# Macaron block (soft-MoE, SSM mixer, soft-MoE): exact dispatch weights kept in PSUM, set-up of the convolution response dealt out over iterations

**Profiler page.** One profiled execution on the slowest core, in us unless ns is written; L12 is line 12 of the kernel. 1 busy time (PEld: TensorE's weight loads), 2 busy tenths in 40 slices (PEclk: granted clock), 3 DMA queues, 4 the chain that ended last, 5 costly groups with the idle time before them and its releaser, 6 DMA issues.

```text
span 1039.4 us, 24326 instructions
## 1 busy us (share of the span) xinstructions
PE 927.8 (89%) x8853; PEld 834.0 (80%) x8853; DVE 826.6 (80%) x1980; ACT 683.4 (66%) x1130; POOL 555.1 (53%) x629
## 2 busy tenths in 40 slices
PE   2678999999999999999967489999999999999988
PEld 2567888888888889888867378888888888888877
DVE  3878877878887787888644488999999999999973
ACT  4545767767776776777525357777777777777753
POOL 2796545554544555454320566666666666666630
PEclk9889999999999999999989579999999999999999
DMA  8211332332222122212369022322222222222232
GB/s 206 48 21 22 69 70 51 81 81 55 46 40 40 20 41 40 39 22 40 81 171 239 1 41 47 51 50 50 50 44 44 44 50 50 50 50 50 50 52 36
DMA packets 186947, 60.73 MB, mean 58 GB/s; under 512 B 135457, under 2 KB 186785, under 8 KB 186913
## 3 DMA queue, kind: packets, MB, share of 16 engines
q1 hardware_dynamic: 186480, 60.14, 27.8%
q10 hardware_dynamic: 432, 0.13, 0.1%
HBM read 22.31 MB, written 4.39 MB: 26 GB/s over the span
## 4 chain that ended last, share of the span: by engine, by line
PE 33%; issue 30%; DVE 16%; POOL 15%; ACT 3%; POOLq 1%; DMA 1%; DVEq 0%; ACTq 0%
PE bankP L1123 7%; DVE E_dl L975 4%; PE bankS L1113 4%; POOL E_cp L542 4%; PE bankA L1014 3%; POOL xnl L537 3%; POOL mT L606 2%; ACT sTh L668 2%; DVE procl L890 2%; POOL xc L514 2%; PE bankL L320 2%; PE bankL L322 2%; PE bankL L321 2%; POOL xc L591 2%; PE bankS L1214 2%
## 5 line engine op out<-in xcount | busy, mean ns | idle before, releaser
L1123 PE MATMUL bankP<-w2s,hT 128*128 128x128 f32 x2048 | 277.6, 280 | 0.0
L1123 PEld LDWEIGHTS bankP<-w2s,hT 128*128 128x128 f32 x2048 | 250.4, 193 | 0.0
L521 POOL TENSOR_TENSOR scale_x<-floor_var,mhalf 128x2 f32<-128x2 f32 x64 | 44.8, 699 | 216.1 <-DVE floor_var L840 216.0
L975 DVE TENSOR_TENSOR E_dl<-E_d,E_dh 128x512 f16<-128x512 f32 x128 | 151.6, 1224 | 2.8 <-ACT E_d L673 1.8
L544 POOL TENSOR_TENSOR E_cp<-E_c,E_cp 128x1024 f16<-128x1024 f32 x64 | 138.6, 2165 | 5.1
L921 DVE TENSOR_REDUCE rowmax<-bankL 128x2 f32<-128x1024 f32 x64 | 78.4, 1224 | 54.1 <-PE bankL L322 52.0
L664 ACT ACTIVATE E_dh<-bankL 128x512 f16<-128x512 f32 x128 | 69.5, 594 | 75.5 <-PE bankL L1094 74.4
L656 ACT ACTIVATE E_c<-bankL,nrowmax 128x512 f32<-128x512 f32 x128 | 81.0, 684 | 48.4 <-DVE nrowmax L923 47.9
L656 ACT ACT_TABLE_LOAD x61 | 78.3, 1283 | 42.4 <-DVE nrowmax L923 41.7
L933 DVE TENSOR_REDUCE colmax<-bankT 128x4 f32<-128x1024 f32 x64 | 78.4, 1224 | 15.4 <-PE bankT L1086 14.1
L542 POOL CAST E_cp<-E_c 128x1024 f16<-128x1024 f32 x64 | 80.0, 1250 | 10.8 <-ACT E_c L656 10.8
(11 more groups left out here) (306 smaller groups left out, 2636.9 us busy)
## 6 DMA issues: line engine op xcount, KB each, us to landing
toep_early<-resp_dram SPq DMA_DIRECT2D x20, 512.0 KB, 5.1
toep_late<-resp_dram SPq DMA_DIRECT2D x12, 512.0 KB, 6.8
x<-in_L_attn_x SPq DMA_DIRECT2D x8, 512.0 KB, 7.2
out_x<-x SPq DMA_DIRECT2D x32, 128.0 KB, 1.8
E_cT<-E_cp SPq DMA_TRANSPOSE x64, 4.3
raw_w<-in_L_ffn_w SPq DMA_DIRECT2D x2, 256.0 KB, 6.0
raw_se<-in_L_ffn_slot_embeds SPq DMA_DIRECT2D x1, 256.0 KB, 6.0
resp_dram<-raw_w SPq DMA_DIRECT2D x1, 192.0 KB, 2.8
```

Source lines behind the costliest of these rows:

```text
L975: e = dve.tensor_tensor(E_dl[:, t, :], E_d[:, t, :], E_dh[:, t, :], ALU.subtract)
L1123: e = pe.matmul(bankP[:, s * D:(s + 1) * D], hT[:, k, s * P:(s + 1) * P], w2s[:, k, :], start=(k == 0 and s == 0), stop=(k == HT - 1), ski ...
```

**Starting point.**

| | us |
|---|---|
| median of 3 runs (lowest, highest) | 1040.25 (1039.14, 1040.74) |
| the profiled execution | 1041.26 |
| its span | 1039.4 |
| busy: TensorE, VectorE, ScalarE, GpSimd | 927.8, 826.6, 683.4, 555.1 |
| two procl of consecutive iterations in the first half's loop start at | 267.11, 282.16 |
| two slots_n of consecutive iterations in the second half's loop start at | 699.44, 712.75 |
| GpSimd in iteration 0: the three responses | 59.24 to 73.63 |

**Task.**

```python
def ffn(x):                                    # 8 experts x 64 slots = 512 slots, hidden 512
    xn = rms_norm(x, gamma_x); se = rms_norm(slot_embeds, gamma_slot)
    logits   = einsum('bsd,etd->bset', xn, se)
    dispatch = softmax(logits, axis=1)         # over the 256 tokens
    slots    = einsum('bsd,bset->betd', xn, dispatch)
    h        = gelu(slots @ w1, approximate=False)
    processed = h @ w2
    combine  = softmax(logits.reshape(b, s, 512), axis=-1)
    return einsum('bnd,bsn->bsd', processed, combine)

x = x + 0.5 * ffn(layernorm(x))
x = x + mixer(layernorm(x))    # in-projection, causal convolution per channel, gate, out-projection, clip
x = x + 0.5 * ffn(layernorm(x))
# the convolution's response of channel d at lag l: sum over 16 states of exp(l * log A[d, n]) * C * B * dt
```

**Modification.** ScalarE writes the exact exponential back over the logits in bankL instead of into an SBUF tile E_d, and VectorE subtracts E_dh from it there. ScalarE no longer waits for the E_dl of the iteration before; TensorE's next logits wait until E_dl is done (before: until the exact exponential was written). The 16 rows of powers move from ahead of ScalarE's loop to the ends of iterations 1 to 4, four rows each; GpSimd's gains move from iteration -1 to 1, the responses from iterations 0 (three) and 1 (one) to 2, 3, 4 and 5 (one each), the fp16 parts from 2 to 6. The response's store and the early Toeplitz loads come four iterations later, the scaling of outT by the gains becomes a step of its own in iteration 4, and the first loop unrolls four more iterations. Some SBUF tiles change places.

```diff
-        E_d = sb("E_d", [P, TT, SLOTS], F32, ffn)
...
-        FFN1 = dict(first=-3, loop_from=3, loop_to=NB - 3, last=NB + 2)
+        FFN1 = dict(first=-3, loop_from=7, loop_to=NB - 3, last=NB + 2)
...
-                if n == 4:
+                if n == 8:
                     sp.wait_ge(resp_s, 4)
                     sp.dma_start(resp_dram[:, :, :], respp[:, :, :]).then_inc(resp_out, 16)
-                if n == 5:
+                if n == 9:
                     sp.wait_ge(resp_out, 16)
                     sp.wait_ge(mix_set, 1)
-                if 5 <= n < 5 + 2 * EARLY:
-                    load_toeplitz((n - 5) // 2, (n - 5) % 2)
+                    sp.wait_ge(outT_s, 1)
+                if 9 <= n < 9 + 2 * EARLY:
+                    load_toeplitz((n - 9) // 2, (n - 9) % 2)
...
-                if i_is(i, -1):
+                if i_is(i, 1):
                     gains()
-                if i_is(i, 0):
-                    for q in range(3):
-                        response(q)
-                if i_is(i, 1):
-                    response(3)
-                if i_is(i, 2):
+                if type(i) is int and 2 <= i < 6:
+                    response(i - 2)
+                if i_is(i, 6):
                     response_parts()
...
-            for n in range(NS):
-                act.activation(powers[:, n, :], lags[:, :], ACT.Exp, scale=logA[:, n:n + 1]).then_inc(powers_s, 1)
+            def decay_powers(q):
...
+                for n in range(q * NS // 4, (q + 1) * NS // 4):
+                    act.activation(powers[:, n, :], lags[:, :], ACT.Exp, scale=logA[:, n:n + 1]).then_inc(powers_s, 1)
...
                 if has(2):
-                    if has(1):
-                        act.wait_ge(Edl_s, i + (base + 2))
                     for t in range(TT):
-                        act.activation(E_d[:, t, :], bankL[:, t, :], ACT.Exp).then_inc(Ed_s[t], 1)
+                        act.activation(bankL[:, t, :], bankL[:, t, :], ACT.Exp).then_inc(Ed_s[t], 1)
...
                 if has(0):
                     projected(0, i)
+                if type(i) is int and 1 <= i < 5:
+                    decay_powers(i - 1)
...
+            def out_scale():
+
                 dve.wait_ge(cbs_s, 1)
-                dve.tensor_scalar(oscale[:, :], ubound[:, :], cbs[:, 0:1], 0.5, ALU.mult, ALU.mult).then_inc(in_row, 1)
+                link(dve.tensor_scalar(oscale[:, :], ubound[:, :], cbs[:, 0:1], 0.5, ALU.mult, ALU.mult))
+                dve.wait_ge(inT_s, 1)
+                dve.tensor_scalar(outT[:, :], outT[:, :], oscale[:, 0:1], None, ALU.mult).then_inc(outT_s, 1)
...
-                        e = dve.tensor_tensor(E_dl[:, t, :], E_d[:, t, :], E_dh[:, t, :], ALU.subtract)
+                        e = dve.tensor_tensor(E_dl[:, t, :], bankL[:, t, :], E_dh[:, t, :], ALU.subtract)
                     e.then_inc(Edl_s, 1)
...
                 if has(1):
-                    pe.wait_ge(Ed_s[TT - 1], i + (base + 2))
+                    pe.wait_ge(Edl_s, i + (base + 2))
```

More of the change, by code:

```diff
@@ L149, in macaron_kernel @@
         ffn = ExitStack()
-        E_d = sb("E_d", [P, TT, SLOTS], F32, ffn)
         E_dh = sb("E_dh", [P, TT, SLOTS], F16, ffn)
         E_dl = sb("E_dl", [P, TT, SLOTS], F16, ffn)
+        xTh = sb("xTh", [P, SEQ], F32R, ffn)
+        xTl = sb("xTl", [P, SEQ], F32R, ffn)
+        xn = sb("xn", [P, TT, D], F32, ffn)
+        xnl = sb("xnl", [P, 2, TT, D], F16, ffn)
         hT = sb("hT", [P, HT, SLOTS], F32, ffn)
@@ L158, in macaron_kernel @@
         slots_n = sb("slots_n", [P, ST, D], F32, ffn)
-        xTh = sb("xTh", [P, SEQ], F32R, ffn)
-        xTl = sb("xTl", [P, SEQ], F32R, ffn)
         procl = sb("procl", [P, ST, D], F16, ffn)
-        xn = sb("xn", [P, TT, D], F32, ffn)
-        xnl = sb("xnl", [P, 2, TT, D], F16, ffn)
         upd = sb("upd", [P, TT, D], F32, ffn)
@@ L248, in macaron_kernel @@
         ones_s, n2_s, nrm_s, in_row = (sem(n) for n in ("ones_s", "n2_s", "nrm_s", "in_row"))
-        inT_ps, inT_s, bias_s, mix_set = (sem(n) for n in ("inT_ps", "inT_s", "bias_s", "mix_set"))
+        inT_ps, inT_s, outT_s, bias_s, mix_set = (sem(n) for n in ("inT_ps", "inT_s", "outT_s", "bias_s", "mix_set"))
         ssm_exp, logA_s, powers_s, cbs_s = (sem(n) for n in ("ssm_exp", "logA_s", "powers_s", "cbs_s"))
@@ L637, in _ @@
             act.activation(w2sq[:, :, :], raw_w2[:, :, :], ACT.Square).then_inc(wsum_s, 1)
[L639 to L642, removed]
-            for n in range(NS):
-                act.activation(powers[:, n, :], lags[:, :], ACT.Exp, scale=logA[:, n:n + 1]).then_inc(powers_s, 1)
+            def decay_powers(q):
+                if q == 0:
+                    act.wait_ge(logA_s, 1)
+                    act.wait_ge(consts, 7)
+                    act.wait_ge(se_sum, 1)
+                    act.wait_ge(wsum_s, 1)
+                for n in range(q * NS // 4, (q + 1) * NS // 4):
+                    act.activation(powers[:, n, :], lags[:, :], ACT.Exp, scale=logA[:, n:n + 1]).then_inc(powers_s, 1)
             def gelu(base, i, tiles):
@@ L793, in in_scale @@
                 link(dve.tensor_scalar(inw[:, 0, :], inw[:, 0, :], rub[:, 0:1], None, ALU.mult))
-                link(dve.tensor_scalar(bias[:, 0:1], bias[:, 0:1], rub[:, 0:1], None, ALU.mult))
+                dve.tensor_scalar(bias[:, 0:1], bias[:, 0:1], rub[:, 0:1], None, ALU.mult).then_inc(in_row, 1)
+            def out_scale():
                 dve.wait_ge(cbs_s, 1)
-                dve.tensor_scalar(oscale[:, :], ubound[:, :], cbs[:, 0:1], 0.5, ALU.mult, ALU.mult).then_inc(in_row, 1)
+                link(dve.tensor_scalar(oscale[:, :], ubound[:, :], cbs[:, 0:1], 0.5, ALU.mult, ALU.mult))
+                dve.wait_ge(inT_s, 1)
+                dve.tensor_scalar(outT[:, :], outT[:, :], oscale[:, 0:1], None, ALU.mult).then_inc(outT_s, 1)
             def in_parts():
@@ L802, in in_parts @@
                 dve.tensor_copy(inT[:, :], bankT[:, 0, 0:2 * D])
-                dve.tensor_scalar(outT[:, :], bankT[:, 0, 2 * D:3 * D], oscale[:, 0:1], None, ALU.mult)\
-                   .then_inc(inT_s, 1)
+                dve.tensor_copy(outT[:, :], bankT[:, 0, 2 * D:3 * D]).then_inc(inT_s, 1)
             def bias_parts():
@@ L989, in ffn_body @@
                     in_parts()
+                if first and i_is(i, 4):
+                    out_scale()
             steps(dve, lambda i, par, has: ffn_body(0, i, par, has), **FFN1)
```

**Forecast.** VectorE was taken to hold up TensorE in the first half, TensorE to bound the second; 28 us (first half) + 4 (second) + 12 (start) = 44 us, 1040 to 996 us, 8 times in 10 between 983 and 1012 us.

**After the run.** Run time went down by 6.2%.

The changed kernel takes 974.99 us (median of 4 runs, 973.87 to 977.82); the ratio to the kernel before is 0.9378, 95% interval 0.9356 to 0.9399. It is faster by 65 us than the kernel before (1040.39 us, median of 4 runs). The forecast was 996 us and its range began at 983 us: the direction was right, the size too small.

The account below looks back on a forecast made before the run.

Parts of the forecast that it names:

- E_dl's new duration: VectorE, first half: with one operand from PSUM, two E_dl subtractions take about 1.4 us instead of 2.87 us.
- The first half, forecast 28 us: First half's loop: procl comes 1.5 us earlier, covering TensorE's whole wait of 1.1 us an iteration, about 28 us.
- The second half, forecast 4 us: Second half, first iterations included: TensorE is busy 128.76 of 130 us, so little to be had, 4 us.
- The set-up, forecast 12 us: Start: moved powers give 6 us, dealt-out responses some 6 us, moved gains 2 us, less 2 us charged; net 12 us.
- The charge of 2 us for the dealt-out work: Four iterations now carry one response each on GpSimd and 1.6 us of powers on ScalarE: 2 us lost.
- The strongest way to slower: E_dl gains no speed, next logits start later, dealt responses delay tokens 2.5 us in four iterations: about 1050 us; slower 0.03.

**Why the prediction was too small.**

The prediction: 44 us, of which 28 us in the first half and 4 us in the second from a faster E_dl, and 12 us from the dealt-out set-up. By the profiled spans the PSUM weights alone gave 39.3 us in the first half and 17.6 us in the second, and the set-up added to them 9.4 us: 66.3 in all.

**What caused the gain.** VectorE's subtraction E_dl, which makes the low part of the dispatch weights, read two SBUF operands while GpSimd worked in SBUF (in the first half's loop on its split of the combine weights, E_cp), and took 677 to 2635 ns (mean 1224 ns); VectorE comes to xTl and procl, for which TensorE waits, only after it. The two at the same time, in the timeline of GpSimd and VectorE before:

```profile
278.13 2.13 POOL L544 TENSOR_TENSOR E_cp<-E_c,E_cp 128x1024 f16<-128x1024 f32 x1
278.54 2.87 DVE L975 TENSOR_TENSOR E_dl<-E_d,E_dh 128x512 f16<-128x512 f32 x2
```

With one operand in PSUM it takes 675 to 692 ns. With that alone changed (the set-up and the tiles' places as before) the kernel took 984.58 us, 55 of the 65 us. With both operands left in SBUF, but GpSimd's combine split cut to a sixteenth in the first half, the subtraction pair took 1.29 us and the first half's loop 13.82 us an iteration, exactly as in the changed kernel; with the second half left as it was, the kernel took 1000.08 us. So in the first half it is the coincidence with GpSimd's work, not the number of SBUF operands and not ScalarE's dropped wait. In the second half it is shown that the place of the operand does it; that GpSimd is the reason there too rests on the overlap in the trace. The Trainium skill's "GPSIMD Engine Reference" (section "8. Key points") has GpSimd share its SBUF interfaces with VectorE, with contention where a VectorE instruction has two SBUF inputs; by that rule E_dl would be slow only beside GpSimd, and the run with GpSimd held back agrees (1.29 us for the pair, 2.87 us before).

**E_dl's new duration: right.** The prediction took it from procl, the same form with one PSUM operand: about 1.4 us for two, measured 1.29 us.

**The first half, forecast 28 us: the term was too small.** "That covers the whole wait of 1.1 us" took the idle time of TensorE's matmuls as the size of the wait. The loop gained 1.30 us an iteration (15.12 to 13.82). And 28 us is only 25 times 1.1 us, where the row read for it had 32.2 us in 29 waits; no reason was given for the smaller sum. The difference in one iteration is visible in the starts of the matmuls. In the timeline of TensorE before, around the wait for procl, and the same place after:

```profile
281.52 0.40 PE L322 MATMUL bankS<-sTh,w1l 128*128 128x512 f32 x1
282.91 0.50 PE L320 MATMUL bankP<-sTh,w1h 128*128 128x512 f32 x1 [0.99 <-DVE procl L890]
283.25 0.39 PE L321 MATMUL bankP<-sTl,w1h 128*128 128x512 f32 x1
...
236.88 0.40 PE L321 MATMUL bankS<-sTh,w1l 128*128 128x512 f32 x1
237.12 0.40 PE L319 MATMUL bankP<-sTh,w1h 128*128 128x512 f32 x1
237.35 0.40 PE L320 MATMUL bankP<-sTl,w1h 128*128 128x512 f32 x1
```

A matmul of this form is shown as busy for 0.40 us, but without a wait the next one starts 0.23 us after it. The idle time of 0.99 us thus stands for a gap of 1.39 us between starts where 0.24 us is usual, and the matmul after it starts 0.34 us later instead of 0.23 us: 1.26 us in all. With the PSUM weights alone the first half became 39.3 us shorter: 5.65 us up to iteration 3, 5.24 us from there to 7, 27.17 us in the 21 iterations from 7 to 28 and 1.22 us behind them. So nearly every iteration gained, not 25 of them.

**The second half, forecast 4 us: this step failed.** The prediction read TensorE's busy share there, 128.76 of 130 us, as a bound that left little to be had. With the PSUM weights alone the second half and its end became 17.6 us shorter (15.94 and 1.65 us); 11.5 us of it lie in 25 iterations of the loop, the rest at both ends was not followed up. The wait was there, hidden in the busy time. The timeline of TensorE before, and the same place after:

```profile
704.53 0.40 PE L322 MATMUL bankS<-sTh,w1l 128*128 128x512 f32 x1
705.02 0.68 PE L1169 MATMUL bankT<-outT,mT 128*128 128x128 f32 x4
705.46 0.48 PE L320 MATMUL bankS<-sTh,w1h 128*128 128x512 f32 x1
...
651.86 0.39 PE L321 MATMUL bankS<-sTh,w1l 128*128 128x512 f32 x1
652.09 0.60 PE L1174 MATMUL bankT<-outT,mT 128*128 128x128 f32 x4
652.45 0.48 PE L319 MATMUL bankS<-sTh,w1h 128*128 128x512 f32 x1
```

Before, 0.93 us lie between the first and the third start, and no idle time is shown at all; after, 0.59 us. The out-projection waited for xTl, since both use the same PSUM bank, and xTl stands right behind E_dl. That is 0.34 us in this iteration; on average an iteration became 0.45 us shorter (13.38 to 12.93), and each of E_dl's two subtractions there went from 928 to 681 ns on average. One more subtraction of 0.6 us at that place of the changed kernel, in the second half alone, lengthened an iteration by 0.43 us and the kernel to 988.48 us. The record that did show the wait lay beside the busy time: the idle time of the weight loads of that matmul. In ten iterations of the kernel before it is 5.2 us, 2.7 us of it put down to xTl and 2.5 us to "issue"; with the PSUM weights alone it is gone.

```profile
L1169 PEld LDWEIGHTS bankT<-outT,mT 128*128 128x128 f32 x40 | 5.2, 190 | 5.2 <-DVE xTl L981 2.7 <-issue 2.5
```

**The set-up, forecast 12 us: nearly right together with the PSUM weights, wrong alone.** The whole change is 9.6 us faster than the PSUM weights alone (974.99 against 984.58 us), the set-up without them only 3.1 us faster than the kernel before (1036.78 against 1039.92 us, measured beside it). Added to the PSUM weights, the set-up makes the start up to iteration 3 13.0 us shorter (105.00 to 92.03) and the four iterations behind it 2.2 us longer (another 1.4 us that the second half then took longer was not followed up); added to the kernel before, 9.7 us shorter and 3.8 us longer. The charge of 2 us for the dealt-out work was about right in the changed kernel. Why the two parts help each other was not tried by itself; that the responses on GpSimd cost more where E_dl still meets GpSimd is an argument from the traces. The profiled starts also differ by up to 2 us in when the first cast comes (26.2 us in the changed kernel, 27.4 us in the one with the extra subtraction, whose start is the same, 28.2 us with the set-up alone), so a microsecond or two of this cannot be placed.

**The strongest way to slower did not happen.** It held that the PSUM operand brings E_dl no speed, that TensorE's next logits start later, and that the four dealt-out responses cost 2.5 us each. E_dl went from 1224 to 683 ns, and the four iterations became 2.2 us longer in all. The next logits now wait for E_dl, but E_dl stands ahead of procl on VectorE, and TensorE waits for procl earlier in its own order: no wait for E_dl shows in the loops of either half.

**What to carry to other kernels.**

A TensorE that is shown as busy for 99% may still wait (here for 0.45 of 13.38 us an iteration): compare the starts of successive matmuls, and look at the idle time of the weight loads, before a busy share is taken as a bound. Look at the spread of a row and not at its mean: E_dl took 677 ns at least and 2635 ns at most, and a look at what GpSimd did in the same microseconds named the cause. Where such a VectorE instruction stands on the path, try one operand in PSUM, or the other engine's work out of the way: here either took an iteration of the first half from 15.12 to 13.82 us.

**What the runs showed of the hardware that was not expected.**

The contention goes both ways. In the second half E_dl met GpSimd's xnl and E_cp cast; they took 1057 and 1497 ns on average before, 657 and 1036 ns in the changed kernel, and 658 and 1038 ns with the PSUM weights alone, where nothing on GpSimd was changed.

It also looks like waiting, not like sharing. In the first half's loop of the kernel before, all 24 E_dl pairs between 112 and 476 us began during GpSimd's E_cp subtraction and ended 1.14 to 1.16 us after it did; a whole pair without GpSimd takes 1.29 us.

An instruction with one SBUF input shows the same picture. VectorE's clip of the update (fp32, one SBUF input, 128x256) was never edited, yet its mean over 620 to 920 us fell:

```profile
L912 DVE TENSOR_SCALAR sig<-upd 128x256 f32<-128x256 f32 x22 | 33.6, 1529 | 0.8
...
L915 DVE TENSOR_SCALAR sig<-upd 128x256 f32<-128x256 f32 x23 | 23.5, 1023 | 0.8
...
L916 DVE TENSOR_SCALAR sig<-upd 128x256 f32<-128x256 f32 x22 | 12.8, 582 | 0.8
```

These are the kernel before, the changed kernel, and the one with the extra subtraction, in which the clip comes later against GpSimd's E_cp subtraction: 1529, 1023 and 582 ns for the same instruction. One of each kind, GpSimd and VectorE, in the kernel before and in the one with the extra subtraction:

```profile
705.51 2.16 POOL L544 TENSOR_TENSOR E_cp<-E_c,E_cp 128x1024 f16<-128x1024 f32 x1
706.27 1.55 DVE L912 TENSOR_SCALAR sig<-upd 128x256 f32<-128x256 f32 x1
...
655.86 2.15 POOL L545 TENSOR_TENSOR E_cp<-E_c,E_cp 128x1024 f16<-128x1024 f32 x1
657.61 0.54 DVE L916 TENSOR_SCALAR sig<-upd 128x256 f32<-128x256 f32 x1
```

In all three kernels each of the 29 clips that began during that subtraction ended 0.14 to 0.17 us after it, however early it had begun; the three others of each kernel took 0.29 to 0.64 us. The same section of the Trainium skill's "GPSIMD Engine Reference" names VectorE instructions in a 2-port perf mode beside those with two SBUF inputs. Whether the clip runs in such a mode no run here shows, and no run held GpSimd back in this place, so for the clip the cause is read from the overlap alone.
